# Both halves of a tile's weighing as one stage, with a redrawn stage order and bank table

**Profiler page.** How to read it: one execution, slowest core, us unless ns; L and a number is a source line. 1 busy time by engine, 2 the same in 40 slices (tenths; PEclk the granted TensorE clock), 3 DMA queues, 4 the chain that set the end, 5 groups by cost and what they waited for, 6 DMA issues and landing times. The chain is left out here.

```text
span 281.3 us, 7732 instructions; the slowest of 8 cores (274.4 to 281.3 us)
## 1 busy us (share of the span) xinstructions
PE 262.1 (93%) x3025; PEld 178.8 (64%) x3025; DVE 194.8 (69%) x465; ACT 142.7 (51%) x301; POOL 149.6 (53%) x161
## 2 busy tenths in 40 slices
PE   5499959999999999999989999999999999999993
PEld 4477737545445465455843777895567868877792
DVE  2344694869899898951779989966658979633441
ACT  1436211766485484665035465763536595465262
POOL 8000570497999886997047876641434674824010
PEclk9999995899999999999999999999999999999996
DMA  4789100000000000000001201100011000200000
GB/s 97 189 248 341 59 0 0 2 1 2 3 0 2 2 2 1 3 2 2 0 2 28 70 2 41 42 2 0 3 38 40 3 14 7 61 21 0 3 20 24
DMA packets 4690, 9.72 MB, mean 35 GB/s; under 512 B 651, under 2 KB 2479, under 8 KB 4399
## 3 DMA queue, kind: packets, MB, share of 16 engines
q1 hardware_dynamic: 4655, 9.24, 12.0%
HBM read 6.54 MB, written 0.30 MB: 24 GB/s over the span
## 5 line engine op out<-in xcount | busy, mean ns | idle before, releaser
L799 DVE TENSOR_REDUCE max_part<-bank_m 116x1 f32<-116x512 f32 x80 | 52.6, 687 | 8.8 <-PE bank_m L630 8.3
L766 ACT ACTIVATE probs<-bank_s 128x464 f32<-128x464 f32 x80 | 41.6, 557 | 14.5 <-PE bank_s L659 9.3
L957 POOL TENSOR_TENSOR sums<-sums,probs 128x580 f32<-128x580 f32 x28 | 39.6, 1415 | 4.4 <-ACT probs L766 1.0
L1568 POOL TENSOR_TENSOR local_rot<-local_rot,local_rot_sin 128x512 f32<-128x512 f32 (+1 forms) x20 | 25.3, 1270 | 26.7 <-DVE local_rot_sin L1461 26.6
L630 PE MATMUL bank_m<-k,q 128*116 128x512 f16 x80 | 33.1, 419 | 3.5 <-DVE max_part L799 3.0
L957 POOL TENSOR_TENSOR sums<-probs 128x580 f32<-128x580 f32 x16 | 22.6, 1413 | 17.9 <-ACT probs L766 16.8
L658 PE MATMUL bank_s<-q,k 128*128 128x116 f16 (+1 forms) x128 | 31.9, 294 | 0.0
L1194 PE MATMUL bank<-ffn,rows_hT 128*128 128x512 f32 (+1 forms) x60 | 30.4, 605 | 1.5 <-DVE rows_hT L1447 1.0
L659 PE MATMUL bank_s<-q,k 128*128 128x116 f16 (+1 forms) x128 | 31.9, 291 | 0.0
L669 PE MATMUL bank_o<-probs,val 128*32 128x145 f32 x512 | 25.6, 295 | 0.0
L1575 POOL TENSOR_TENSOR local_rot<-local_rot,local_rinv 128x512 f32<-128x512 f32 (+1 forms) x20 | 20.5, 1042 | 7.6 <-DVE local_rinv L1482 7.1
(11 more groups left out here) (192 smaller groups left out, 563.9 us busy)
## 6 DMA issues: line engine op xcount, KB each, us to landing
ffn<-in_ffn SPq DMA_DIRECT2D x2, 1668.0 KB, 15.9
v_cross<-v_own SPq DMA_DIRECT2D x18, 130.0 KB, 2.3
mla_vo<-in_mla_vo SPq DMA_DIRECT2D x1, 644.0 KB, 7.1
rope<-in_rope SPq DMA_DIRECT2D x1, 640.0 KB, 18.4
early<-in_early SPq DMA_DIRECT2D x1, 321.5 KB, 5.5
mla_qk<-in_mla_qk SPq DMA_DIRECT2D x1, 260.0 KB, 9.1
x<-in_x_own SPq DMA_DIRECT2D x1, 256.0 KB
wmod<-in_wmod SPq DMA_DIRECT2D x1, 256.0 KB, 5.6
```

Of the source, the lines that this page charges most:

```text
L766: act.activation(out, of, ACT.Exp).then_inc(exp_done, 1)
L799: dve.tensor_reduce(max_part[0:T, u % 2, t, j:j + 1], bank_m[(u * MAXIMA + i) % NMB][0:T, :], AX.X, ALU.max, negate=True).then_inc(max_fre ...
L957: pool.tensor_tensor(sums[:, u % 2, n, :], before, probs[:, t, :], ALU.add).then_inc(sum_step, 1)
L1568: pool.tensor_tensor(both, both, flat(rot_sin[0:t.w, t.two, i]), ALU.add).then_inc(added[i], 1)
```

**Old kernel.**

| | us |
|---|---|
| time before, median of 3 | 282.5 (282.37 to 283.07) |
| the profiled execution | 283.35 |
| its span, slowest core (the fastest 274.4) | 281.3 |
| TensorE busy | 262.1 (93%) |
| VectorE busy | 194.8 (69%) |
| ScalarE busy | 142.7 (51%) |
| GpSimd busy | 149.6 (53%) |

**Reference program.**

```python
# B, S, D = 4, 1024, 128; 8 heads; two local layers, heads of 64, windows of 64
h = _layernorm(x) * (1 + ca) + sa
x = x + ga * attention(h)                       # full attention over 1024 keys, done first
h = _layernorm(x) * (1 + cb) + sb
x = x + gb * local(h)                           # DEPTH = 2 layers, below
...
def _layer(x, wqkv, qs, ksc, wo, lg, lb, w1, b1, w2, b2):
    h = shift_token(x)
    q, k, v = split(h @ wqkv)
    q, k = l2norm(q) * qs, l2norm(k) * ksc
    q, k = rotary_xpos(q, k)
    # local attention: each window of 64 rows sees itself and the window before it
    attn = softmax(where(mask, -max, (q * 8) @ k.T))
    o = attn @ v                                # the weighing
    x = x + o @ wo
    h = layernorm(shift_token(x)) * lg + lb
    a, g = split(h @ w1 + b1)
    return x + (a * gelu(g)) @ w2 + b2
```

**Change tried.** The weighing of a tile becomes one stage on TensorE: the waits come first, then for each of the two halves the wait for its bank and its matmuls. The division stays in two halves. The whole table of order and the table of banks are replaced; no operation, operand or size changes. In the diff, rows of the two tables are cut to those that bear on the text.

```diff
-HALF_STAGES = ("maximum", "diagonal", "shift", "exp", "weigh", "divide")
+HALF_STAGES = ("maximum", "diagonal", "shift", "exp", "divide")
...
 LOCAL_AT = dict(
...
-    load=(0.93, 3.32, 7.05, 43.12, 61.52, 75.65),
+    load=(0.93, 3.32, 5.33, 42.67, 64.83, 81.84),
...
-    maxima=(12.80, 18.26, 28.56, 33.50, 47.61, 61.79, 67.99, 83.81, 86.14, 96.40),
-    score=(13.96, 19.42, 31.36, 34.66, 51.25, 66.82, 69.15, 84.97, 87.30, 99.43),
+    maxima=(13.41, 18.98, 29.60, 34.13, 47.64, 63.66, 71.76, 87.65, 88.77, 100.87),
+    score=(14.57, 21.75, 32.35, 38.39, 51.07, 72.87, 74.12, 89.88, 91.13, 106.24),
...
-    weigh=((20.64, 21.15), (23.49, 24.00), (35.87, 36.38), (43.39, 43.90), (53.65, 54.15), (75.76, 76.77), (76.27, 77.28), (91.16, 91.67),
-           (92.18, 92.68), (102.05, 102.56)),
+    weigh=(20.14, 24.84, 41.06, 46.03, 53.84, 78.22, 79.78, 94.45, 97.45, 108.27),
...
-    oT=(23.00, 25.88, 40.00, 45.33, 59.06, 78.70, 80.00, 95.46, 95.90, 104.92),
+    oT=(24.34, 27.33, 45.54, 48.80, 56.74, 82.34, 83.64, 96.96, 100.38, 110.75),
...
-    proj=(24.55, 27.63, 42.23, 46.68, 60.63, 80.89, 81.77, 97.61, 98.49, 106.09),
+    proj=(27.78, 28.66, 49.25, 50.13, 60.90, 84.53, 86.28, 99.50, 102.04, 111.87),
...
-    turn_x=(29.77, 48.82, 63.00, 83.54, 100.36, 107.84),
+    turn_x=(30.76, 52.27, 63.55, 93.94, 103.79, 113.31),
...
-    mean=(30.88, 49.90, 63.92, 88.51, 101.57, 108.77),
+    mean=(31.87, 53.35, 65.91, 96.28, 105.75, 114.70),
...
-    var=(32.80, 52.30, 66.65, 90.68, 103.16, 110.21),
+    var=(33.65, 55.45, 67.75, 99.06, 107.44, 115.69),
...
-    up=((36.93, 37.80, 38.67), (54.71, 55.58, 56.45), (70.36, 70.94), (93.72, 94.59, 100.70), (105.22, 106.97, 107.90), (111.66, 112.02)),
+    up=((35.73, 36.60, 37.47), (57.85, 58.72, 59.58), (71.34, 75.63), (102.92, 104.01, 104.88), (109.88, 111.00, 114.82), (117.11, 117.47)),
...
-    down=(40.91, 59.30, 73.47, 103.59, 110.33, 113.87),
-    r_out=(42.45, 60.85, 74.83, 107.40, 111.88, 114.75),
+    down=(39.69, 62.22, 77.51, 113.37, 117.84, 120.17),
+    r_out=(41.23, 63.98, 80.54, 116.98, 120.04, 121.05),
...
 LOCAL_BANK = dict(
...
-    maxima=((7, 6), (3, 6), (3, 2), (5, 2), (0, 1), (1, 2), (5, 7), (4, 6), (7, 5), (4, 0)),
-    score=((0, 1), (4, 0), (1, 7), (0, 4), (5, 2), (2, 6), (0, 1), (3, 0), (1, 4), (2, 3)),
-    weigh=((1, 3), (3, 4), (1, 6), (0, 1), (6, 5), (7, 4), (3, 0), (5, 2), (3, 0), (6, 1)),
+    maxima=((5, 6), (5, 1), (7, 2), (5, 1), (2, 0), (1, 7), (0, 1), (2, 5), (7, 4), (7, 5)),
+    score=((1, 4), (5, 1), (4, 7), (6, 2), (7, 4), (3, 2), (6, 0), (6, 3), (0, 2), (2, 0)),
+    weigh=((0, 4), (5, 1), (5, 4), (7, 4), (5, 1), (3, 1), (2, 6), (1, 6), (0, 1), (1, 6)),
...
-            elif name == "weigh":
-                take((name, which[0].n, which[1]), 1)
-            elif name in ("maxima", "score"):
-                for r in range(2):
-                    take((name, which[0].n, r), 1)
+            elif name in ("maxima", "score", "weigh"):
+                for i in range(2):
+                    take((name, which[0].n, i), 1)
...
-            def weigh(t, i):
-                bank = use["weigh", t.n, i]
-                if i == 0:
-                    for r in range(2):
-                        use["score", t.n, r].wait_read(pe)
-                    use["v", t.n].wait_read(pe)
-                    pe.wait_ge(v_moved, 16 * (t.n + 1))
-                    wait(pe, v_passed, 16 * t.moved)
-                bank.wait_free(pe)
-                for n in range(LH // 2):
-                    h = i * LH // 2 + n
...
-                mm.then_inc(bank.full, 1)
+            def weigh(t):
+                for r in range(2):
+                    use["score", t.n, r].wait_read(pe)
+                use["v", t.n].wait_read(pe)
+                pe.wait_ge(v_moved, 16 * (t.n + 1))
+                wait(pe, v_passed, 16 * t.moved)
+                for i in range(2):
+                    bank = use["weigh", t.n, i]
+                    bank.wait_free(pe)
+                    for n in range(LH // 2):
+                        h = i * LH // 2 + n
...
+                    mm.then_inc(bank.full, 1)
```

More of the change, by code:

```diff
@@ L968 @@
 SHARE_STAGES = ("up", "gelu", "hidden")
-HALF_STAGES = ("maximum", "diagonal", "shift", "exp", "weigh", "divide")
+HALF_STAGES = ("maximum", "diagonal", "shift", "exp", "divide")
 LOCAL_AT = dict(
-    norm=(0.00, 0.67, 1.47, 1.68, 1.88),
+    norm=(0.00, 0.67, 0.88, 1.47, 1.68),
     modulate=(0.00, 1.02, 1.93, 2.85, 3.76),
-    load=(0.93, 3.32, 7.05, 43.12, 61.52, 75.65),
[L975 to L999, removed]
-    maxima=(12.80, 18.26, 28.56, 33.50, 47.61, 61.79, 67.99, 83.81, 86.14, 96.40),
-    score=(13.96, 19.42, 31.36, 34.66, 51.25, 66.82, 69.15, 84.97, 87.30, 99.43),
[L1002 to L1009, removed]
-    weigh=((20.64, 21.15), (23.49, 24.00), (35.87, 36.38), (43.39, 43.90), (53.65, 54.15), (75.76, 76.77), (76.27, 77.28), (91.16, 91.67),
-           (92.18, 92.68), (102.05, 102.56)),
-    divide=((21.36, 21.91), (24.49, 25.04), (36.60, 37.14), (44.11, 44.66), (54.87, 55.41), (76.61, 77.80), (78.34, 78.89), (91.89, 92.43),
-            (93.38, 93.92), (103.42, 103.97)),
-    oT=(23.00, 25.88, 40.00, 45.33, 59.06, 78.70, 80.00, 95.46, 95.90, 104.92),
-    oT_out=(23.66, 26.54, 41.04, 46.03, 59.52, 79.41, 80.71, 96.12, 96.62, 105.38),
-    proj=(24.55, 27.63, 42.23, 46.68, 60.63, 80.89, 81.77, 97.61, 98.49, 106.09),
-    x_out=(28.84, 29.04, 43.33, 47.78, 62.38, 82.80, 83.01, 98.99, 99.59, 107.19),
-    z_out=(0.00, 0.00, 0.00, 0.00, 0.00, 85.40, 89.58, 99.84, 100.79, 107.54),
-    turn_x=(29.77, 48.82, 63.00, 83.54, 100.36, 107.84),
-    turn_x_out=(30.21, 49.26, 63.28, 85.29, 100.80, 108.12),
-    turn_x_shift=(30.21, 49.26, 63.28, 85.80, 100.80, 108.12),
-    mean=(30.88, 49.90, 63.92, 88.51, 101.57, 108.77),
-    cen=(31.76, 50.93, 64.63, 89.16, 102.22, 109.19),
-    cen2=(32.23, 51.52, 66.12, 89.88, 102.69, 109.89),
-    var=(32.80, 52.30, 66.65, 90.68, 103.16, 110.21),
-    rstd=(33.51, 52.99, 67.36, 91.69, 103.81, 110.54),
-    hn=(34.38, 53.85, 68.63, 92.97, 104.68, 111.09),
-    up=((36.93, 37.80, 38.67), (54.71, 55.58, 56.45), (70.36, 70.94), (93.72, 94.59, 100.70), (105.22, 106.97, 107.90), (111.66, 112.02)),
-    gelu=((38.02, 38.89, 38.67), (55.79, 56.66, 56.45), (70.94, 70.94), (98.40, 99.14, 100.70), (106.96, 108.24, 107.90), (112.24, 112.02)),
-    hidden=((36.93, 39.41, 39.84), (54.71, 57.27, 57.82), (70.36, 72.51), (93.72, 99.80, 102.56), (105.22, 108.76, 109.34),
-            (111.66, 113.03)),
-    down=(40.91, 59.30, 73.47, 103.59, 110.33, 113.87),
-    r_out=(42.45, 60.85, 74.83, 107.40, 111.88, 114.75),
-    send=(0.00, 0.00, 0.00, 107.87, 112.35, 115.09))
@@ L1036 @@
-LOCAL_BANK = dict(
[L1037 to L1042, removed]
-    maxima=((7, 6), (3, 6), (3, 2), (5, 2), (0, 1), (1, 2), (5, 7), (4, 6), (7, 5), (4, 0)),
-    score=((0, 1), (4, 0), (1, 7), (0, 4), (5, 2), (2, 6), (0, 1), (3, 0), (1, 4), (2, 3)),
-    weigh=((1, 3), (3, 4), (1, 6), (0, 1), (6, 5), (7, 4), (3, 0), (5, 2), (3, 0), (6, 1)),
[L1046 to L1052, removed]
+    load=(0.93, 3.32, 5.33, 42.67, 64.83, 81.84),
@@ new lines @@
+    load_out=(1.26, 4.04, 6.04, 43.11, 65.26, 82.11),
+    load_shift=(1.26, 3.93, 7.63, 43.11, 65.26, 82.11),
+    q=(1.60, 4.47, 7.22, 9.81, 16.31, 43.82, 52.49, 66.03, 67.87, 82.78),
+    k=(2.46, 5.50, 8.08, 11.11, 18.05, 44.68, 55.88, 66.89, 69.62, 85.42),
+    v=(3.54, 6.36, 8.94, 12.41, 23.48, 56.98, 65.05, 70.48, 76.21, 93.08),
+    q_out=(2.68, 5.54, 9.21, 11.77, 20.60, 45.48, 53.57, 67.11, 70.39, 84.00),
+    rot_q=(4.27, 11.18, 16.56, 24.44, 36.18, 46.12, 62.21, 69.65, 74.30, 84.64),
@@ new lines @@
+    sum_q=(3.32, 7.91, 15.95, 23.23, 27.78, 50.18, 56.25, 67.76, 72.28, 85.96),
+    add_q=(5.73, 12.74, 18.86, 25.90, 37.64, 51.04, 63.67, 75.15, 78.62, 86.10),
+    scale_q=(9.28, 14.07, 24.49, 27.92, 40.91, 58.13, 66.37, 77.50, 81.51, 92.08),
+    k_out=(3.54, 8.22, 9.71, 17.02, 25.50, 45.97, 56.96, 67.97, 75.74, 86.49),
+    rot_k=(6.19, 9.74, 13.12, 17.88, 28.38, 51.44, 58.60, 70.97, 77.55, 87.14),
+    sum_k=(5.59, 9.14, 19.19, 23.83, 30.12, 54.34, 57.99, 68.62, 76.95, 88.46),
+    add_k=(7.65, 11.52, 17.63, 20.08, 38.87, 52.90, 64.89, 72.43, 82.63, 93.20),
@@ new lines @@
+    scale_k=(10.40, 15.19, 23.37, 29.04, 42.03, 59.25, 67.49, 76.38, 83.96, 95.09),
+    floor=(7.51, 11.06, 19.89, 25.76, 32.14, 55.04, 60.75, 69.32, 78.87, 90.48),
+    rnorm=(7.74, 11.29, 20.12, 26.00, 32.64, 55.27, 62.95, 72.06, 79.10, 90.71),
+    newton=(8.52, 12.50, 22.61, 27.16, 33.46, 57.37, 65.61, 75.62, 80.75, 91.32),
+    v_out=(4.62, 8.72, 10.21, 24.48, 44.68, 61.95, 68.87, 71.56, 87.49, 94.16),
+    move=(5.27, 9.36, 11.36, 25.13, 45.33, 62.60, 69.52, 72.21, 88.14, 94.80),
+    pass_on=(10.06, 25.83, 27.83, 29.83, 45.34, 63.30, 72.91, 80.00, 88.84, 94.81),
@@ new lines @@
+    qT=(10.67, 15.87, 26.45, 30.98, 43.11, 60.45, 68.74, 81.39, 84.09, 94.16),
+    qT_out=(12.26, 16.52, 27.11, 31.64, 43.89, 61.46, 69.39, 82.23, 86.99, 100.43),
```

(77 more changed lines are left out.)

**Estimate beforehand.** The prediction took TensorE as the bound in the local layers and summed 282.5 + 4.0 of added waits - 1.3 given back = 285.2 us, with a range of 280.0 to 289.0 us.

**Outcome.** New time over old: 1.0069, so slower.

The changed kernel takes 285.03 us (median of 5, 284.07 to 285.33) against 282.95 us before (median of 5): the ratio is 1.0069, with a 95% interval of 1.0042 to 1.0095. It is slower by about 2.0 us. Some executions of every kernel are much longer at a lower granted clock (315.72 us once for a kernel of 283 us); the ratios leave them out, the medians of the experiments do not.

A forecast was written before the change was run, and what follows sets the result against it.

The forecast's parts named there:

- the merging is worth nothing: Tile weighing on TensorE: its 32 matmul passes already run in one piece of 1.08 us, so merging gains nothing.
- the second tile's scores wait some 0.5 us for the banks of its maxima: Local layers, second tile: scores reuse banks 5 and 1 with one weighing between, so TensorE waits some 0.5 us.
- The seven or so more places at 0.5 us each: Second layer and fifth and last groups: places with little work between producer and consumer, each adding 0.5 us of wait.
- the 4.0 us that the prediction set: Local layers on TensorE: total of added waits, the second tile's scores and about seven more places at 0.5 us each.
- The 1.3 us given back by the down behind the last up: End of the local layers: a down placed behind the last up hides about 1.3 us of the 3.5 us waits.
- the stretch in which the prediction counted waits: TensorE from about 157 us to 270 us and behind it: old waits add up to 3.5 us, the most recoverable.
- the case in which the new order would win: TensorE finds inputs ready in the new places and the 3.5 us of waits mostly go: 279.5 us; faster had chance 0.27.

**Why the prediction was right, and where it was wrong.**

The prediction was 285.2 us, slower, in a range of 280.0 to 289.0 us; 285.03 us was measured, a ratio of 1.0069 (1.0042 to 1.0095). The direction came out, and the time too, but the account behind them only in part, and that the time came so near is partly luck. The prediction added 2.7 us to 282.5 us, while 2.0 us were lost against a kernel before that by then had a median of 282.95 us; and its terms miss in ways that cancel.

**The main cause.** Some 0.9 us of the loss is one block on ScalarE near the end: 1.28 us of table load for the gate (the gelu of the feed-forward part), 1.3 us of gates with the copy of the fifth group's transposed rows between them, and 1.28 us to load the exp table back. The new order puts the fourth group's ups (the matmuls whose results the gates read) right ahead of the mean of the fifth group's layernorm, so the block starts only then, and the copy, the squares and the exp that TensorE needs for the mean, for var and for the last weighing stand in and behind it. In the order before it ran under the last tile's maxima (2.7 us) and two projections, and ScalarE idled 2.6 us behind it. With the load alone moved into ScalarE's idle 4.8 us, the changed kernel's stretch on TensorE from the first transpose to the last matmul of the local layers falls from 136.16 to 135.25 us (134.52 us before), and its time from 1.0069 to 1.0030 of before; with both loads gone (a square in place of the gelu) the stretch is 135.2 us on five cores and the ratio 1.0032. The reverse shows it too: those ups put late into the order of before, with nothing else moved but their gates and hidden rows, cost 2.85 us ahead of the last weighing and give a ratio of 1.0132, part of which is TensorE's granted clock, which fell to 0.50 behind the waits on three cores.

The Trainium skill, "ScalarE: Activation LUTs", section "What ACT_TABLE_LOAD costs", gives about 1283 ns for a load and a further 1380 ns of drain for each switch. The 1.28 us agree. The drain doesn't show in these traces: the gates start 0.01 us behind the load (256.13 + 1.28, then 257.42 us), and the load 0.02 us behind the last gate.

**That the merging is worth nothing** was right. Done alone on the kernel before, it gave a ratio of 0.9994 (0.9977 to 1.0011) and the same stretch, 134.5 us, or 135.2 us where the last down (the second matmul of the feed-forward part) is slow.

**That the second tile's scores wait some 0.5 us for the banks of its maxima** was right as such: the wait is 0.59 us. But it is not why the kernel is slower. At the last tile's maxima, 108 us into the stretch, the new order is 0.2 us late in all; it had got rid of waits of 0.66 us for the third load's rows, 0.34 us for divided rows and 0.51 us for the gate on the way.

**The seven or so more places at 0.5 us each** were wrong in most of their places. Of the seven, three show a wait in the new order: 0.15 us at the second layer's last weighing, 0.38 us at the last group's transpose and 0.96 us at its up, 1.5 us where 3.5 us were set. The load of the second layer behind the first rows out, the second layer's scores, the first up of the fifth group and the last group's mean wait for nothing. Two new waits were not named, 0.53 us at the load of the second layer's last tile and 0.67 us at the fifth group's mean, and two old ones grew by 0.35 us. With the 0.59 us of the scores all this is 3.6 us, close to the 4.0 us that the prediction set, by luck. ScalarE's order, which decided at the mean, had no term in the sum.

**The 1.3 us given back by the down behind the last up** is the step that failed most clearly. The wait ahead of the last down did fall by 1.38 us, from 2.21 to 0.83 us, but the up, whose filler the down had been, now waits 0.96 us, where the prediction had set 0.5 us. So it had 0.8 us of gain for this place, and putting the down back alone costs only 0.15 us of the stretch (136.16 to 136.3 us), or 0.3 to 0.5 us on the three cores where the last down then ran slower. A gain that the prediction did not have is in the clock: in the order before, behind 2.2 us of wait, the last down took 1.55 us at a granted clock of 0.50 on six of eight cores, and in the new order it takes 0.87 us on all. The other gain, the old waits that the new order ended (1.5 us in all, 0.66 us of them ahead of the stretch in which the prediction counted waits), was in no term of the sum; the prediction had it only as the case in which the new order would win. So what is given back in visible waits is 1.38 + 1.5 = 2.9 us, and the balance of visible waits is 5.38 us in the new order less 4.64 us in the old, +0.74 us, where the prediction has +2.7 us.

**What shows as no idle time.** The stretch grew by 1.64 us, and idle time on TensorE only by 0.74 us. The profile counts a matmul as busy to its modelled end, and a wait that ends before that is hidden: the up of four passes ahead of the fifth group's mean took 1.70 us from its start to the mean's instead of 0.86 us, where the profile shows 0.67 us of idle time; var took 0.83 instead of 0.54 us with 0.15 us shown. Starts against starts give the cost of a wait.

**What stays open.** With the block out of the way 0.7 us of the stretch's 1.6 us remain. About 0.2 us of them were lost ahead of the last tile's maxima and 0.4 us behind the last weighing, though the idle time shown is about the same there in both orders (2.54 against 2.58 us, and 2.17 against 2.21 us). Behind the weighing the last group's transpose, mean and var have other matmuls between them than before; no run isolated any of this. The times say 2.0 us (1.2 to 2.7), the stretch 1.0 to 1.6 us; the six cores of before that end with a slow down account for the spread of the latter.

**What to carry to other kernels.**

In a fixed order a change of ScalarE's function table is a block with two loads. Here each took 1.28 us, and the block began only when its first input came, behind 4.81 us of idle time. So put that input where the bottleneck has long work left that needs nothing from behind the block, or load the table in idle time ahead of the wait. Moving the one stage that showed the wait helped nothing here, as the next one stood behind the same block. When two orders of a packed engine are compared, read how far each has come at the same stage, from start to start, rather than counting its new waits.

**What the runs showed of the hardware that was not expected.**

In the changed kernel a wait of 0.67 us stands ahead of the fifth group's mean, and all eight cores have the same stretch within 0.04 us. With the copy of the transposed rows moved ahead of the gates, a wait of 1.06 us stands ahead of var instead, some 2 us of work later. TensorE reaches the last weighing at the same point of the stretch (118.6 us), but the granted clock, which stayed at 1.00 on two cores (stretch 136.2 us), fell to 0.50 on six (138.9 to 140.6 us), with the same order on all. The kernel's time rose from 285.03 to 288.04 us. The Trainium skill, "TensorE: Matmul & The Clock Gate", section "What's actually happening", says that the clock follows how busy the engine has been of late; the traces agree so far, as it fell behind the waits (0.72, then 0.50), but the same waits left two cores alone. So an edit that leaves the order's progress as it was, and only moves and gathers idle time, can cost a per cent.
